# Selective scan: one VectorE product for both channel halves, and a gate that keeps its first sum in PSUM

**Profiler page.** The page is one execution under the profiler, slowest core; times in us unless marked ns, Lnnn a source line. Parts: engine busy times, 40 slices in busy tenths (PEclk is TensorE's granted clock), DMA queues, the critical chain, the costliest instruction groups (busy, mean ns, idle before and its releaser), DMA issues. The chain is left out here.

```text
span 1569.7 us, 21100 instructions
## 1 busy us (share of the span) xinstructions
PE 1170.6 (75%) x5892; PEld 577.1 (37%) x5892; DVE 1153.0 (73%) x1924; ACT 841.5 (54%) x1288; POOL 756.7 (48%) x666
## 2 busy tenths in 40 slices
PE   5769868888299888873599859774776777767775
PEld 3435412222299722210354449621232332322332
DVE  6768778888155488840773636497999999999996
ACT  4433157777188777774132214487555555555652
POOL 3221075660000143454111530276988888888884
PEclk8789989999699999998699979997999998999999
DMA  3548013341244322221112413200000000000001
GB/s 115 181 139 256 1 54 105 117 132 52 67 123 132 97 57 75 66 55 47 55 41 99 133 60 85 68 28 14 0 1 0 1 1 1 0 0 0 0 1 53
DMA packets 133755, 98.58 MB, mean 63 GB/s; under 512 B 27503, under 2 KB 119873, under 8 KB 133665
## 3 DMA queue, kind: packets, MB, share of 16 engines
q1 hardware_dynamic: 125473, 80.73, 17.6%
q0 software_dynamic: 8192, 16.79, 3.5%
HBM read 48.76 MB, written 40.24 MB: 57 GB/s over the span
## 5 line engine op out<-in xcount | busy, mean ns | idle before, releaser
L1833 POOL TENSOR_TENSOR y_dbu<-y_du,y_bs 128x512 f32<-128x512 f32 x256 | 321.1, 1278 | 60.2 <-ACT y_bs L1913 59.4
L1968 DVE TENSOR_TENSOR_SCAN y_h<-y_p_da,y_dbu 128x512 f32<-128x512 f32 x256 | 299.4, 1209 | 18.3 <-POOL y_dbu L1833 15.7
L662 ACT ACTIVATE pr<-p_r 128x1024 f32<-128x1024 f32 x256 | 259.9, 1023 | 95.9 <-PE p_r L573 92.8
L684 DVE TENSOR_REDUCE nmax_sb<-p_r 128x2 f32<-128x1024 f32 x224 | 263.6, 1220 | 34.7 <-PE p_r L550 32.5
L1866 PE MATMUL y_p_y<-y_hc,ident_sb 128*128 128x512 f32 x512 | 264.9, 635 | 27.8 <-DVE y_yz L1986 16.2
L1928 ACT ACTIVATE y_p_da<-y_dl,A_neg_sb 128x512 f32<-128x512 f32 x256 | 177.0, 692 | 197.2 <-DVE y_h L1968 196.9
L61 POOL DMA_INDIRECT hold_sb<-a_answers,aslot_sb x96 | 90.8, 946 | 160.1 <-POOLq L992 131.6
L583 PE MATMUL p_o<-pr,va 128*32 128x512 f32 x1024 | 138.1, 612 | 17.5 <-ACT pr L662 9.0
L1866 PEld LDWEIGHTS y_p_y<-y_hc,ident_sb 128*128 128x128 f32 x512 | 97.3, 199 | 124.9 <-issue 62.4
L1979 DVE TENSOR_TENSOR y_hc<-y_h,y_p_c 128x512 f32<-128x512 f32 x192 | 120.8, 671 | 0.0
L550 PE MATMUL p_r<-ks_sb,qs_sb 48*128 48x512 bf16 x448 | 88.7, 392 | 34.2 <-ACT pr L662 26.3
(11 more groups left out here) (276 smaller groups left out, 2021.8 us busy)
## 6 DMA issues: line engine op xcount, KB each, us to landing
a_table<-zeros_sb SPq DMA_DIRECT2D x1, 7168.0 KB, 32.8
axs<-a_table SPq DMA_DIRECT2D x28, 256.0 KB, 2.9
a_answers<-ay SPq DMA_DIRECT2D x28, 256.0 KB, 2.2
hold_sb<-in_L_ffn_gate_up_proj SPq DMA_DIRECT2D x1, 4096.0 KB, 14.4
q_parts<-qk_p SPq DMA_DIRECT2D x8, 384.0 KB, 2.6
k_parts<-qk_p SPq DMA_DIRECT2D x8, 384.0 KB, 3.3
qs_sb<-q_parts SPq DMA_DIRECT2D x32, 96.0 KB
ks_sb<-k_parts SPq DMA_DIRECT2D x32, 96.0 KB
```

The costliest lines, as they stand in the source:

```text
L662: nc.scalar.activation(pr[:, w % 2, 2 * x:2 * x + 2], p_r[:, bank("st", 2 * w + x)], ACT.Exp).then_inc(exp_done, 1)
L684: nc.vector.tensor_reduce(nmax[:, t, h:h + HQ + 1:HQ], p_r[:, bank("max", p)], AX.X, ALU.max, negate=True).then_inc(max_done, 1)
L1833: nc.gpsimd.tensor_tensor(dbu[:, n % 2, c], du[:, u, c], bs[:, n % 2], ALU.mult).then_inc(dbu_done, 1)
L1968: nc.vector.tensor_tensor_scan(h[:, n % 4, c], p_da[:, c], dbu[:, n % 2, c], 0.0, ALU.mult, ALU.add).then_inc(h_done, 1)
```

**Starting point.**

| what | value |
|---|---|
| median of 3 runs | 1574.11 us (1574.09 to 1574.69) |
| the profiled execution's own time | 1571.37 us |
| its span | 1569.7 us |
| PE busy over the span | 1170.6 us (75%) |
| DVE busy | 1153.0 us (73%) |
| ACT busy | 841.5 us (54%) |
| POOL busy | 756.7 us (48%) |

**Reference program.**

```python
deltaA = jnp.exp(jnp.einsum('bld,dn->bldn', delta, A))
deltaBu = jnp.einsum('bld,bln,bld->bldn', delta, B, u)
...
def step(h, inp):
    dA, dBu, Ct = inp
    h = dA * h + dBu
    y = jnp.einsum('bdn,bn->bd', h, Ct)
    return (h, y)
...
y = y + u * D
...
y = y * _silu(res)          # the gate
return y @ out_proj_w + residual
```

**Modification.** VectorE's h*C of a state becomes one instruction of 128x1024 elements for both channel halves, with C read from PSUM once for each half through a broadcast axis of stride 0. It signals once instead of twice, and it waits for the last matmul on both halves of its buffer instead of each half for its own. GpSimd's share stays two instructions. The gate's first step, u*D + y, is written back to `p_y` in PSUM instead of `yz` in SBUF, and its second step multiplies `p_y` by g into `yz`. The next entry's first matmul into `p_y` therefore waits for the gate's second step, no longer for the first.

```diff
-        HC_DVE = (NS - K_POOL) * NC
+        HC_DVE = NS - K_POOL
...
-            return hc_done, b * HC_DVE + sum(not on_pool(m) for m in range(n)) * NC + c + 1
+            return hc_done, b * HC_DVE + sum(not on_pool(m) for m in range(n)) + 1
...
                     if n == 0 and not first:
-                        pe.wait_ge(yu, (b - 1) * NC + c + 1)
+                        pe.wait_ge(yz_done, (b - 1) * NC + c + 1)
...
             def times_c(b, n, first):
 
-                for c in range(NC):
-                    at = (b * NS + n) * NC + c
-                    dve.wait_ge(c_done, b * NS + n + 1)
-                    dve.wait_ge(h_done, at + 1)
-                    if not (first and n < 4):
-                        dve.wait_ge(y_sum, at - 4 * NC + 1)
-                    nc.vector.tensor_tensor(hc[:, n % 4, c], h[:, n % 4, c], p_c[:, n % 2], ALU.mult).then_inc(hc_done, 1)
+                at = (b * NS + n) * NC + NC
+                dve.wait_ge(c_done, b * NS + n + 1)
+                dve.wait_ge(h_done, at)
+                if not (first and n < 4):
+                    dve.wait_ge(y_sum, at - 4 * NC)
+                nc.vector.tensor_tensor(hc[:, n % 4], h[:, n % 4], p_c[:, n % 2].unsqueeze(1).to_broadcast([P, NC, L]),
+                                        ALU.mult).then_inc(hc_done, 1)
 
             def gate(b, u):
...
-                    nc.vector.scalar_tensor_tensor(out=yz[:, u, c], in0=R["u"][:, c, tok], scalar=dpar[:, c:c + 1],
+                    nc.vector.scalar_tensor_tensor(out=p_y[:, c], in0=R["u"][:, c, tok], scalar=dpar[:, c:c + 1],
                                                    in1=p_y[:, c], op0=ALU.mult, op1=ALU.add).then_inc(yu, 1)
                 for c in range(NC):
                     dve.wait_ge(yu, b * NC + c + 1)
-                    nc.vector.tensor_tensor(yz[:, u, c], yz[:, u, c], R["g"][:, c, tok], ALU.mult).then_inc(yz_done, 1)
+                    nc.vector.tensor_tensor(yz[:, u, c], p_y[:, c], R["g"][:, c, tok], ALU.mult).then_inc(yz_done, 1)
```

**Effect.** Change in run time: -0.47%.

The changed kernel takes 1566.74 us where the kernel before takes 1574.28 us on the same chip: a ratio of 0.9953 with an interval of 0.9937 to 0.9968, that is 7.4 us less (5.0 to 9.9). The direction and the range held; the forecast was 12 us less.

The account below looks back on a forecast made before the run. The prediction took VectorE, nearly without idle time in the scan stage, to set the pace around the gate. Gate -10, h*C -2.5 and end +0.5 gave -12 us: 1562 us, range 1557 to 1567.

Parts of the forecast that it names:

- The gate's second step: Gate on VectorE: with one operand from PSUM, 1.44 us less in each of seven batches, 10 us; last batch gains nothing.
- The first step: Gate on VectorE: u*D + y, 1.38 us a pair, was taken to cost as much when it writes to PSUM.
- The joint h*C: VectorE's h*C: about 0.04 us saved by each of 96 joint instructions, 4 us, of which some 60%, 2.5 us, counted.
- The step that failed: TensorE at each batch's start: waits about 1.3 us for the gate's second step, which the four h*C buffers cover.
- The end of the kernel: Very end: TensorE gets the first half of h*C 0.6 us later, not covered by the buffers there; 0.5 us added.
- The strongest rival: h*C: broadcast operand makes the joint product 1.5 us instead of 1.22, adding 23 us, near 1585 us; slower had 0.04.

**Why the prediction was right in its direction and too large in its size.**

**What made the kernel faster.** The kernel takes 7.4 us less because VectorE, which paces the scan stage, does its work of one batch entry in about 2.1 us less: 1.4 us in the gate, the rest in the twelve products h*C. More than half of that is given back, 7.6 of 13.5 us from the first gate to the last, because TensorE now comes too late with the row B of later states. VectorE's part came as the prediction said, or better. The gate's second step, two SBUF operands beside a busy GpSimd, took 2.70 us for its pair; with one operand in PSUM it takes 1.28 us, and the next scan starts 1.41 us earlier after the gate's start (1.44 us was forecast). The first step, which now writes to PSUM, costs the same, 738 and 737 ns. The joint h*C was sized too small: the prediction compared durations (1.26 and 1.22 us, 0.04 us each), but what counts is the pace from one instruction's start to the next one's, which fell from 1.18 to 1.115 us, 0.065 us for each of 96. It also arrived in better part: with the joint product alone the middle entry (from the fourth gate to the fifth) took 58.25 us instead of 58.90, 0.65 us of the 0.78 us that twelve products save, where 60% had been counted.

**Contention.** The Trainium skill, page "GPSIMD Engine Reference", section "Specifications", says that GpSimd shares its SBUF interfaces with VectorE and that the two contend where VectorE has two SBUF inputs. The trace agrees: the same pair of products took 2.70 us beside GpSimd and 1.29 us in the last batch entry without it, and GpSimd's own pairs took 2.94 and 2.93 us beside that gate, 2.49 us beside the changed one.

**The fixed cost.** The Trainium skill, page "VectorE: DVE Perf Modes", section "The TRN2 errata", says that part of the time of an instruction that reads SBUF is fixed, so that one large tile pays it once. The trace agrees in direction: one product of 1024 elements takes 0.065 us less from start to start than two of 512.

**The step that failed.** The prediction granted that TensorE starts later at each entry, about 1.3 us, and said that the four h*C buffers cover this. It looked at the wrong product of TensorE. The sums have slack, but TensorE works in the order of its program, as its timeline shows, and behind the late sum stand the rows B of the next states, which ScalarE, GpSimd and the scan need soon. Before, TensorE started its sum 3.14 us ahead of the scan of state 3. The change takes from this lead twice: TensorE waits for the gate's second step, and the scan behind the shorter gate comes earlier. 0.46 us is left, and the 10.9 us of work up to the row B of state 7, the projection among it, then end 1.09 us after ScalarE was ready for the row. ScalarE waits 18.3 us for such rows over the stage (0.0 before), and the scans of states 7 and 8 wait 0.67 and 1.47 us for GpSimd (nothing and 0.94 before). Over the stage the scans wait 27.9 us instead of 18.3; some 3 us of this came also in kernels where TensorE was not late (21.2 us with the joint product alone), there too as waits for GpSimd, with which a faster VectorE catches up, and 6 to 7 us go with the lateness.

**Its size.** The middle entry takes 57.95 us instead of 58.90, 0.95 us less, where VectorE's own saving brings 2.1 us when TensorE is not late. That was measured in two ways. With the same short gate and joint product, but TensorE released by the gate's first step (the second step multiplied by a row of C in PSUM in place of g), it took 56.77 us and the kernel 0.9919 of the kernel before. With the change as it is and the projection moved four states later, it took 56.78 us and the kernel 0.9907, against 0.9953 for the change itself. The same move in the kernel before gave nothing (1.0003). So the lateness costs about 1.2 us in the middle entry and 7.6 us from the first gate to the last (397.0 us against 389.4 and 389.3), more than half of the saving, and this is why 7.4 us came and not 12 or more.

**What it was not.** It was not the moved wait by itself: in the kernel before, with TensorE waiting for the gate's second step, the time stayed (1.0002), since behind the long gate the lead was still 1.54 us. Nor was it the joint product: alone it gave 4.4 us. Beside the short gate it seems to give nothing in the middle entry (57.98 us with the gate alone, 57.95 with both). Behind the scan of state 8 it still gives 0.57 us there. Before that scan TensorE's row B sets the time, so what VectorE saves does not arrive, and the stretch is even 0.54 us longer (20.49 and 19.95 us), because TensorE's second sum behind the gate took 2.48 us instead of 1.94, at a lower granted clock.

**The end of the kernel.** 0.5 us was added for the later first half of the last product. From the last four scans to the last addition it is 14.05 us, 13.99 before, so the end grew by 0.06 us.

**The range.** The range of 1557 to 1567 us around the forecast of 1562 holds the measured 1566.74 us by only 0.3 us, and that is luck: the two errors point against each other, since the products were worth more than counted (4.4 us alone, 2.5 counted) and the lateness was not counted at all. The strongest rival, a slow broadcast operand, did not come: the 1024-element product took 1193 ns, not 1.5 us. Its time was also added up wrongly: by the prediction's own terms (23 us more, 10 us less for the gate, 0.5 us more at the end) it would have been about 1588 us, not the 1585 that stand there.

**What to carry to other kernels.**

When a change lets an engine start later, look at everything that this engine does behind that point in program order, not only at the product whose buffer is discussed: here the sum had slack, and the row B queued behind it had at least 1.6 us of it (3.14 us of lead, where 1.54 was still enough). Count the lead against the engine that needs the result, for a faster consumer uses it up as much as a later producer does; two edits that are free or good alone can cost together. Where such a lead is short, work that nobody needs soon (here the projection) is to be moved behind the stretch: that alone brought as much again as the change.

**What the runs showed of the hardware that was not expected.**

TensorE's first sums behind a gate are slow, at most gates and in both kernels, and this makes its 10.9 us of work longer. Its timeline in the kernel after:

```profile
1328.16 3.78 PE L1866 MATMUL y_p_y<-y_hc,ident_sb 128*128 128x512 f32 x4 [3.54 <-DVE y_yz L1990]
1331.73 0.63 PE L1858 MATMUL y_p_c<-hold_sb 96*128 x1
...
1332.59 2.48 PE L1866 MATMUL y_p_y<-y_hc,ident_sb 128*128 128x512 f32 x4
...
1335.34 1.88 PE L1866 MATMUL y_p_y<-y_hc,ident_sb 128*128 128x512 f32 x4
```

Four matmuls take 3.78 us after the idle time of 3.54 us, and 1.88 us some 7 us later. The granted clock in the windows of the kernel after (us, busy time of each engine, then the clock as a share of full speed) shows the level, 0.50, the lower level of 1.2 GHz, behind the gate of an earlier entry:

```profile
1214.50:1217.50 3.00, 3.00 (x5) 1.09 (x5) 3.00 (x4) 1.42 (x3) 1.39 (x2) 0.50 0.00 0
1218.00:1222.00 4.00, 4.00 (x16) 2.05 (x15) 4.00 (x5) 2.29 (x5) 3.93 (x4) 1.00 0.00 0
```

At the middle entry the kernel before has the same: 3.78 us for the same four behind an idle time of 2.28 us, with a granted clock of 0.50. Over the seven gates it has not. There the four take 1.98 to 3.78 us in the kernel before, behind 2.28 to 2.37 us of idle time, and 3.75 to 3.78 us at every gate of the kernel after, behind 3.54 to 3.63 us. So the low clock is part of why a lead of 0.46 us is not enough: at the rate of the later rows these four would be 1.9 us shorter. By itself it makes nothing late: with the wait alone moved the four took 3.78 us in the middle entry too, and with 1.54 us of lead the scan of state 8 waited no longer than in the kernel before (0.93 and 0.94 us).

How long the clock stays low differs as well. With the gate alone the second sum of the middle entry was shorter:

```profile
1332.83 1.94 PE L1866 MATMUL y_p_y<-y_hc,ident_sb 128*128 128x512 f32 x4
```

The granted clock from 1330 to 1334 us was 0.63 there and 0.53 in the kernel after. The 0.54 us between the two sums is the whole difference between the two kernels from the gate to the scan of state 8. Why the clock came back earlier there stays open: in the kernel after with the projection later, which has the joint product too, the second sum took 1.88 to 2.57 us over the seven gates. No run here kept TensorE busy through the gate, so what that would bring is open.
